# First node stage of a two-layer graph network: the order of two GpSimd operations in a chunk

### What does this kernel compute?

```python
h = jnp.maximum(_layernorm(x, axis=-1), 0.0)
x = x + _L0_gnn_ref(h, edge_index, edge_attr_4, ...)      # gathers h[dst], sums messages by src
# inside the layer, per node:  u0 = ... + xs @ Lu_s * INV8
#                              u1 = ... + einsum('nui,uw->nwi', xv, Lu_v) * INV_SQRT32
h = jnp.maximum(_layernorm(x, axis=-1), 0.0)
x = x + _L1_gnn_ref(h, node_vec1, src, dst, edge_attr_4, edge_attr_64, ...)
```

### Which lines change?

In every step of the first node stage GpSimd runs `copy_ends` of chunk s + 2 first, and `mask` of chunk s after it. The operations, their waits and their buffers are the same.

```diff
                 def mask(turn, b):
                     c = CB * turn + b
                     pool.wait_ge(compared, c + 1)
                     wait_for(pool, rep_done, c - 2, NRP)
                     nc.gpsimd.tensor_tensor(hit[b % 3][:, :, :], ...).then_inc(masked, 1)
 
                 def copy_ends(turn, b):
                     c = CB * turn + b
                     pool.wait_ge(h_done, c + 1)
                     wait_for(pool, hT_made, 2 * (c - 1), 2 * NCH)
                     ...
 
-                in_turns(pool, NRP, CB, (mask, 0, NRP), (copy_ends, 2, NCH))
+                in_turns(pool, NRP, CB, (copy_ends, 2, NCH), (mask, 0, NRP))
```

### What did one profiled run look like?

One profiled execution on the slowest core, in us unless ns is written; L12 is line 12 of the kernel. 1 busy time (PEld: TensorE's weight loads), 2 busy tenths in 40 slices (PEclk: granted clock), 3 DMA queues, 4 the chain that ended last, 5 costly groups with the idle time before them and its releaser, 6 DMA issues. The chain is left out here.

```text
span 4962.6 us, 77270 instructions
## 1 busy us (share of the span) xinstructions
PE 4487.9 (90%) x23237; PEld 2122.9 (43%) x23237; DVE 3704.4 (75%) x6065; ACT 1522.2 (31%) x3266; POOL 3690.7 (74%) x2051
## 2 busy tenths in 40 slices
PE   4888699999999999999999999999577777778999
PEld 2666233333333333333333233332376667765665
DVE  3888588888888888888888888888444444437886
ACT  4555111111111111111111111110366666635775
POOL 1223688888888888888888888886577777764666
PEclk9888799999999999999999999999777777778999
DMA  6887777777777777777777777776233333337885
GB/s 190 290 289 249 192 191 196 187 194 198 192 200 197 200 200 190 192 191 192 198 194 198 194 198 200 194 191 170 46 62 62 61 62 62 62 35 302 310 309 220
DMA packets 621652, 901.00 MB, mean 182 GB/s; under 512 B 211382, under 2 KB 564897, under 8 KB 621566
## 3 DMA queue, kind: packets, MB, share of 16 engines
q1 hardware_dynamic: 403663, 813.16, 56.5%
q0 software_dynamic: 214400, 85.00, 11.6%
q10 hardware_dynamic: 3503, 1.79, 0.2%
HBM read 656.85 MB, written 241.31 MB: 181 GB/s over the span
## 5 line engine op out<-in xcount | busy, mean ns | idle before, releaser
L834 POOL TENSOR_TENSOR e_duoP<-e_x_v,e_a_v 128x1000 f32<-128x1000 f32 x400 | 1067.7, 3061 | 20.1 <-PE e_ps_u L1037 20.1
L927 DVE TENSOR_TENSOR e_prod<-e_ps_y,e_a_v 128x1500 f32<-128x1500 f32 x400 | 687.3, 1718 | 266.2 <-PE e_ps_r L1094 261.8
L1037 PE MATMUL e_ps_u<-e_duoD,t_w_pair 128*64 128x500 f32 x3200 | 789.5, 599 | 0.0
L890 DVE TENSOR_TENSOR e_duoD<-e_x_s,e_a_s 128x1000 f32<-128x1000 f32 x600 | 679.9, 1202 | 11.0 <-DMA e_a_s<-a_s 9.5
L927 DVE TENSOR_TENSOR e_prod<-e_ps_y,e_x_v 128x1500 f32<-128x1500 f32 x400 | 683.4, 1709 | 0.0
L1037 PE MATMUL e_ps_u<-e_duoP,t_w_pair 128*64 128x500 f32 x2400 | 592.6, 600 | 17.5 <-POOL e_duoP L825 17.5
L849 POOL DMA_INDIRECT x<-e_total,e_put x200 | 415.2, 2076 | 258.8 <-issue 162.1
L825 POOL TENSOR_TENSOR e_duoP<-e_x_s,e_a_s 128x1000 f32<-128x1000 f32 x200 | 497.5, 2905 | 21.0 <-DMA e_a_s<-a_s 17.2
L981 ACT COPY e_sums<-e_ps_u 128x500 f32<-128x500 f32 x50 | 28.8, 576 | 1348.3 <-PE e_ps_u L1037 1348.3
L815 POOL DMA_INDIRECT e_rows<-h,e_ends x200 | 364.9, 1824 | 96.4 <-issue 69.4
L1083 PE MATMUL e_ps_y<-e_sT,t_w_vec 64*128 64x500 f32 x1600 | 431.0, 626 | 3.8 <-DVE e_prod L927 3.8
(11 more groups left out here) (201 smaller groups left out, 8181.4 us busy)
## 6 DMA issues: line engine op xcount, KB each, us to landing
e_a_v<-a_v SPq DMA_DIRECT2D x600, 250.0 KB, 5.1
e_a_s<-a_s SPq DMA_DIRECT2D x400, 250.0 KB
e_x_v<-x_v SPq DMA_DIRECT2D x300, 250.0 KB, 6.0
e_x_s<-x_s SPq DMA_DIRECT2D x200, 250.0 KB
n_pre<-agg SPq DMA_DIRECT2D x49, 768.0 KB, 6.6
n_odd<-agg_odd SPq DMA_DIRECT2D x49, 768.0 KB, 7.6
agg<-e_zero SPq DMA_DIRECT2D x200, 187.5 KB
agg_odd<-e_zero SPq DMA_DIRECT2D x200, 187.5 KB
```

The costliest lines, as they stand in the source:

```text
L834: nc.gpsimd.tensor_tensor(out[:, :, :], bcast(x_v[:, i, k, :], 1, 2), a_v[:, i, 2 * m:2 * m + 2, :], ALU.mult).then_inc(made_p, 1)
L890: nc.vector.tensor_tensor(out[:, :, :], bcast(x_s[:, k, :], 1, 2), a_s[:, 2 * m:2 * m + 2, :], ALU.mult).then_inc(made_d, 1)
L927: nc.vector.tensor_tensor(prod[y % 3][:, :, :], bcast(w, 1, 3), by, ALU.mult).then_inc(y_used, 1)
L1037: ins = nc.tensor.matmul(ps_u[half, 0:GE], T["w_pair"][:, first + n, :], x[:, n, :], start=(q == 0), stop=(q == len(BOTH) - 1))
```

### How long did it take before?

| | |
|---|---|
| time, median of 3 runs | 4972.98 us |
| profiled execution | 4964.39 us |
| its span | 4962.6 us |
| PE busy in the span | 4487.9 us (90%) |
| DVE busy | 3704.4 us (75%) |
| ACT busy | 1522.2 us (31%) |
| POOL busy | 3690.7 us (74%) |

### What was expected?

GpSimd holds up TensorE, which holds up VectorE; floors were VectorE's 7.43 us and DMA's 7.67 us. Taking 8.0 us a chunk, 0.52 us times 48 chunks saves 25 us of 4973: 4948 us, likely 4922 to 4966.

### What happened to the run time?

Change in run time: -0.48%.

The changed kernel takes 4944.82 us (median of 5 runs, 4939.24 to 4946.0), the kernel before 4969.02 us (median of 5, 4964.15 to 4978.13). The ratio is 0.9952, 95% interval 0.9939 to 0.9965: 24 us faster. The spans of the profiled executions differ by as much (4962.6 and 4938.9 us), and all of it lies in the first node stage: from the first to the last repeats reduction it takes 397.44 us before and 373.88 us after, 23.6 us less.

A forecast was written before the change was run, and what follows sets the result against it.

The forecast's parts named there:

- The cause: First node stage: GpSimd's mask of 2.15 us delays the ends' copy; TensorE's resulting wait, 1.77 us per two chunks, falls away.
- both floors: First node stage, per chunk: VectorE needs 7.43 us, the DMA engines 7.67 us; neither was expected to be reached in full.
- The sum: First node stage: 8.0 us a chunk instead of 8.52; 0.52 us times 48 chunks is 25 us of 4973 us.
- the 42 and 41 us: Bounds on the first node stage's gain: 42 us from TensorE's wait alone, 41 us from the DMA floor.
- The mask has slack: GpSimd, first node stage: mask moves from 304.61 to about 304.7 us; its reader is the next step's reduction.
- VectorE needs 7.43 us: First node stage: VectorE's floor per chunk is 7.43 us, from the step in which it waited little.
- The DMA engines need 7.67 us: First node stage: DMA engines are busy 0.90 of the time; at 1.00 a chunk would take 7.67 us.
- TensorE may still lose its clock: First node stage: TensorE, then idle over 1 us a chunk, may drop to its low clock now and then.
- The way to a slower kernel: First node stage: TensorE idle and at low clock in every chunk, 9.4 us a chunk, 5015 us; chance of slower 0.05.

### Why was the prediction right in its outcome, and which of its floors were not?

The prediction was 4948 us, faster, by 8.0 us a chunk instead of 8.52; measured were 4944.82 us, and 7.98 us on average over the first 44 steps of the profiled execution, where the kernel before has 8.54. The cause was foreseen; that the size came out so close is partly luck, as both floors behind the 8.0 us were wrong.

**The cause.** The ends of a chunk's features stood behind a mask of 2.13 us on GpSimd, and TensorE waited for them in every second chunk: 15 times, 26.6 us in all, in 250 us. After the change this wait is 0.3 us. That the delay of the copy, and not the place of the mask, is the cause was shown from both sides: with the copy given to ScalarE and the mask where it had been, the kernel took 4933.33 us against 4967.55; with the new order and a product of the mask's size ahead of the copy, it took 4992.45 us and TensorE waited 32.2 us for the ends in a window of 350 us. (The latter overshoots by 25 us; it also pushes the mask into VectorE's next step, and what that costs was not separated.)

**The sum.** Before, 22 slow steps of about 9.63 us alternated with steps of about 7.45 us, 48 us above an even pace of 7.45. The prediction took 25 us of the 42 us that the wait itself adds up to. Measured: the usual step became 7.61 to 7.70 us, some 7 to 8 us lost over 44 steps, and 11 steps of 8.31 to 9.64 us remained, together 15.3 us above 7.61. 48 less these two is about 25 us; the stage became 23.6 us shorter. (The predicted range reached down to 4922 us, 51 us below 4973, past the 42 and 41 us that were named as its bounds.)

**Where the other part of the wait went.** The windows of the first 44 steps, the kernel before and then the changed one (stretch, its length, busy time and number of instructions of TensorE, its weight loads, VectorE, ScalarE and GpSimd, then TensorE's granted clock, DMA share, GB/s):

```profile
94.17:469.88 375.71, 336.80 (x1498) 245.34 (x1498) 310.65 (x1146) 219.58 (x572) 108.89 (x88) 0.80 0.87 289
95.84:446.79 350.95, 326.39 (x1498) 235.96 (x1498) 319.40 (x1145) 220.09 (x574) 110.18 (x89) 0.83 0.92 308
```

For the same 1498 matmuls TensorE was idle for 38.9 us before and for 24.6 us after; it was busy for 336.8 and 326.4 us. So 14.4 of the 24.8 us are idle time and 10.4 us are work done at a higher clock. The wait for the ends did fall away, as predicted, but a wait for the normalised features took the place of more than half of it. In the kernel before, each of the 20 long waits for the ends between 95 and 430 us (1.61 to 1.84 us) was followed by a stretch at the lower level, as in its timeline from 304 to 309 us:

```profile
304.21 0.59 PE L548 MATMUL n_ps_o<-t_w_lin_end,n_hTend 64*128 64x192 f32 x2
...
307.15 0.47 PE L534 MATMUL n_ps_e<-t_ident,n_ends 128*128 128x128 f32 x1 [1.77 <-POOL n_ends L488]
...
308.62 1.00 PE L548 MATMUL n_ps_o<-t_w_lin_end,n_hTend 64*128 64x192 f32 x2
```

How much the wait would have cost without that low clock is not shown, as no run kept TensorE busy in the old order. By an estimate it is little: with the column copied first, at a clock of 1.00, TensorE is busy for 282.5 us in 44 steps; with 38.9 us of waiting that is 7.30 us a step, less than the 7.45 us of the usual step before.

**The mask has slack: right for its reader, incomplete otherwise.** The mask's reader is the reduction of the next step, and no wait of it for the mask is among the waits from 95 to 460 us, before or after. But the mask, now behind the copy of the ends, runs later, and VectorE's copy of a column of node attributes (8 values per partition) meets it: 0.17 us alone, 0.73 to 0.83 us in every second step before, 0.48 to 1.14 us in 35 of 49 copies now.

**VectorE needs 7.43 us: this step was wrong.** The prediction took the shorter step of the kernel before, in which VectorE is hardly idle, for what VectorE needs. That step of 7.43 us held 0.74 us for the copy of the column, most of it waiting; in the step before it the same copy took 0.17 us. The row, from the timeline of the kernel before:

```profile
306.04 0.74 DVE L453 COPY n_base<-t_a_all 128x8 f32 x1
```

With the copy moved ahead of the additions in the changed kernel, the same work took 6.84 to 7.12 us a step, and the kernel 4902.39 us. The floor that the changed kernel ran at, 7.61 us, was this work plus a longer wait.

**The DMA engines need 7.67 us: this step was wrong.** The prediction read the DMA engines' busy share of 0.90 as if the time of a step could fall in proportion until the share is 1.00, and no further. The changed kernel's own usual step of 7.61 us lies under that floor already, and the kernel with the column copied first ran at 6.84 us, its DMA share at 0.98 to 1.00 and 351 to 366 GB/s, where the kernel before had 0.90 and 292 GB/s. The two wrong floors lie near the pace that was reached for another reason, so the total came out well by luck.

**TensorE may still lose its clock: right, and its size was not given.** TensorE waited 1.10 and 1.39 us for the normalised features in two following steps, and then ran at the lower of its two levels. With six extra transposes, whose result is not used, put ahead of that wait, the granted clock was 1.00 and the kernel took 4924.38 us: the low clock costs the changed kernel some 20 us. The way to a slower kernel, the low clock in every chunk, did not come about: the mean granted clock from 95 to 460 us rose from 0.80 to 0.83.

### What carries over to other kernels?

In an in-order queue, put the operation whose reader is next on the path ahead of one that has a whole step of slack, even where both are ready at about the same time. Before calling the busy time of an engine its floor, look whether one operation has two durations: the longer one may be a wait that the profile counts as work. A busy share of the DMA engines near one is no proof that they set the pace.

### What did the runs show of the hardware that was not expected?

A small operation of VectorE can be held until an operation of GpSimd ends, and the profile shows it as a long operation, not as a wait. In the changed kernel 35 of the 49 copies of 128x8 values take 0.48 to 1.14 us and not 0.17 us, and every one of the 35 ends 0.02 to 0.04 us after an operation of GpSimd; in the kernel before the same holds for all 22 that take 0.73 to 0.83 us. Three pairs of ends: in the changed kernel the copy of 128x8 values ends at 303.68 us and the mask at 303.65; with the column copied first, the copy ends at 303.53 us and GpSimd's copy of the ends at 303.50; with the delay put back, the shift ends at 275.91 us and the mask at 275.88. The additions, which read one operand from PSUM, keep their 481 ns beside a mask. The Trainium skill, "SBUF — State Buffer", section "Who interferes with whom", says that VectorE and GpSimd share a pair of SBUF ports, that VectorE copies in a two-port mode contend for it, and VectorE instructions with two SBUF inputs do so with a GpSimd instruction that reads SBUF, and that whoever issues second is blocked for the whole instruction of the other. The trace agrees, down to the 0.03 us between the ends, for the copy and for the shift with its two SBUF inputs; the mode in which the copy ran is in no row.

The share of time in which the DMA engines count as busy does not go with the bytes: from 0.90 (330 to 380 us of the kernel before) to 1.00 (280 to 330 us with the column copied first) it rose by a ninth, and the bytes per second from 292 to 366 GB/s, by a quarter.
